# First stack of the prologue in two halves of the tokens, with index transposes and V tiles between the fills

## The diff under test

The vector bias is loaded first and cut ahead of the row statistics, and the presetting of ks (which the stack needs) moves behind the first projection. The first stack is fetched in two halves of the tokens: the first half (twelve copies on SP) once two quarters of the parts are stored, the second half once all are stored, six copies on SP and six on ACT. Four fills that read only the first half come first. The index transposes, now in the three sc banks instead of the ring, come one by one behind seven of the fills, and the two V tiles behind the second and third fill of group 1. The body is not changed.

```diff
--- before.py
+++ after.py
@@ -123,6 +123,8 @@
         groups = range(1, NG + 2 if nxt else NG)
         return [(g, f) for g in groups for f in range(NF) if fill_unit(g, f) == u]
 
+    FIRST = [4, 5, len(FILLS) + 4, len(FILLS) + 5]
+    FIRST += [f for f in range(NF) if f not in FIRST]
     EARLY = [f for f in range(NF) if fill_unit(1, f) < 0]
 
     NPER = NU // 2
@@ -208,8 +210,9 @@
         return first + [job for job in place_jobs(carry, nxt)[p] if job[0] not in NO_BANK] + second
 
 
-    START_TURNS = turns(sum([pair_uses(0, f) for f in range(NF)], []) + [("N", 0)] + [("V", t) for t in range(EARLY_V)]
-                        + sum([pair_uses(1, f) for f in EARLY], []))
+    EARLY_JOBS = {1: ("V", 0), 2: ("V", 1)}
+    START_TURNS = turns(sum([pair_uses(0, f) for f in FIRST], []) + [("N", 0)]
+                        + sum([pair_uses(1, f) + ([EARLY_JOBS[f]] if f in EARLY_JOBS else []) for f in EARLY], []))
     TAIL_TURNS = dict(zip(TAIL, (0, 1, 2, 0)))
     BODY_TURNS = {(carry, nxt): turns([use for p in range(NP) for use in period_uses(p, carry, nxt)] + TAIL)
                   for carry, nxt in ((False, True), (True, True), (True, False))}
@@ -340,7 +343,7 @@
         p1_ready, steps_made, scale_ready = sem("p1_ready"), sem("steps_made"), sem("scale_ready")
         parts_ready, parts_stored = sem("parts_ready"), sem("parts_stored")
         stack_ready = [sem(f"stack_ready{g}") for g in range(NG)]
-        stack_free = sem("stack_free")
+        stack_free, stack_early = sem("stack_free"), sem("stack_early")
         fill_ready = sem("fill_ready")
         mcut_ready, mcutT_ready = sem("mcut_ready"), sem("mcutT_ready")
         shift_ready = sem("shift_ready")
@@ -399,16 +402,28 @@
         YB = [RING[1], RING[2]]
         TB = [ov[:, :], RING[0]]
 
+        def stack_pieces(g, rows, which=(0, 1)):
+
+            p0, pieces = (g % 2) * (GH * HD), []
+            for i in which:
+                dst, half, terms = ((qs[g], g // 2, Q_PART), (ks[g], 2 + g // 2, K_PART))[i]
+                for j, part in enumerate(terms):
+                    heads = parts_dram[part, half, p0:p0 + GH * HD, rows].rearrange("(h e d) s -> e d h s", e=2, d=HD)
+                    for par in range(2):
+                        r = HALF * par + HD * j
+                        pieces.append((dst[r:r + HD, :, rows], heads[par]))
+            return pieces
+
         block = ctx.enter_context(nc.Block())
 
 
         @block.sync
         def _(sp):
             n = Tally(sp)
+            sp.dma_start(bias_row[:, 0:3 * D], b_qkv.partition_broadcast(3)).then_inc(bias_in, 16)
+            sp.dma_start(bias_row[:, 3 * D:], b_out.partition_broadcast(3)).then_inc(bias_in, 16)
             for i in range(RT // 2):
                 sp.dma_start(xin[:, 2 * i:2 * i + 2, :], x_rows[0][:, 2 * i:2 * i + 2, :]).then_inc(x_first[i], 16)
-            sp.dma_start(bias_row[:, 0:3 * D], b_qkv.partition_broadcast(3)).then_inc(bias_in, 16)
-            sp.dma_start(bias_row[:, 3 * D:], b_out.partition_broadcast(3)).then_inc(bias_in, 16)
             sp.dma_start(w_stage, w_qkv.rearrange("(k p) n -> p k n", p=P)).then_inc(weights_in, 16)
             sp.dma_start(lnw[:, 0:D], q_ln_w.partition_broadcast(P)).then_inc(consts_in, 16)
             sp.dma_start(lnw[:, D:], k_ln_w.partition_broadcast(P)).then_inc(consts_in, 16)
@@ -419,25 +434,20 @@
             sp.dma_start(wout_stage, w_out.rearrange("(k p) n -> p k n", p=P)).then_inc(wout_in, 16)
             sp.dma_start(lut_sb[:, :], lut.partition_broadcast(P)).then_inc(consts_in, 16)
 
-            def parts_out(quarters):
+            def parts_out(quarters, all_in=0):
 
                 for i in quarters:
                     sp.wait_ge(parts_ready, n(parts_ready))
                     cols = slice(i * S // 4, (i + 1) * S // 4)
                     sp.dma_start(parts_dram[:, :, :, cols].rearrange("i a p s -> p i a s"),
                                  parts[:, :, :, cols]).then_inc(parts_stored, 16)
-                if 3 in quarters:
-                    sp.wait_ge(parts_stored, n(parts_stored, 4 * 16))
-
-            def stack(g):
-
-                p0 = (g % 2) * (GH * HD)
-                for dst, half, terms in ((qs[g], g // 2, Q_PART), (ks[g], 2 + g // 2, K_PART)):
-                    for j, part in enumerate(terms):
-                        heads = parts_dram[part, half, p0:p0 + GH * HD, :].rearrange("(h e d) s -> e d h s", e=2, d=HD)
-                        for par in range(2):
-                            r = HALF * par + HD * j
-                            sp.dma_start(dst[r:r + HD, :, :], heads[par]).then_inc(stack_ready[g], 16)
+                if all_in:
+                    sp.wait_ge(parts_stored, n(parts_stored, all_in * 16))
+
+            def stack(g, rows=slice(0, S)):
+
+                for to, part in stack_pieces(g, rows):
+                    sp.dma_start(to, part).then_inc(stack_ready[g], 16)
 
             def shift(g):
 
@@ -454,9 +464,15 @@
                 sp.dma_start(x2_dram[bass.ds(r0 + t * P, P), :], x2t[:, t % 2, :]).then_inc(x2_stored[t % 2], 16)
 
             sp.sem_inc(stack_free, 1)
-            parts_out(range(4))
+            early, late = slice(0, S // 2), slice(S // 2, S)
+            parts_out((0, 1), 2)
             sp.wait_ge(steps_made, 1)
-            for g in range(NG - 1):
+            for to, part in stack_pieces(0, early):
+                sp.dma_start(to, part).then_inc(stack_early, 16)
+            parts_out((2, 3), 2)
+            for to, part in stack_pieces(0, late, (0,)):
+                sp.dma_start(to, part).then_inc(stack_ready[0], 16)
+            for g in range(1, NG - 1):
                 stack(g)
             shift(0)
 
@@ -481,7 +497,7 @@
                 shift(2)
                 if nxt:
                     sp.wait_ge(stack_free, n(stack_free))
-                    parts_out((2, 3))
+                    parts_out((2, 3), 4)
                     stack(0)
                 shift(3)
                 if nxt:
@@ -663,13 +679,17 @@
             act.wait_ge(wout_in, 16)
             nc.scalar.copy(woh[:, :, :], wout_stage).then_inc(w_hi, 1)
 
+            act.wait_ge(parts_stored, 4 * 16)
+            act.wait_ge(steps_made, 1)
+            for to, part in stack_pieces(0, slice(S // 2, S), (1,)):
+                act.dma_start(to, part).then_inc(stack_ready[0], 16)
             act.wait_ge(idx_padded, 1)
             for seq, (parts0, rows, to, _) in enumerate(IDX_BANKS):
                 act.wait_ge(idx_bank, seq + 1)
                 for p0 in parts0:
                     for c0, at, cols in to:
                         last = nc.scalar.copy(idxT[p0:p0 + rows, c0:c0 + cols],
-                                              PROLOGUE[seq % 4].bitcast(BF16)[p0:p0 + rows, at:at + cols])
+                                              scf[:, seq % NSC, :].bitcast(BF16)[p0:p0 + rows, at:at + cols])
                 last.then_inc(idx_bank_free, 1)
             act.wait_ge(vaug_made, 1)
             banks.turns = START_TURNS
@@ -776,11 +796,6 @@
             nc.vector.memset(bias[:, :], 0.0)
             nc.vector.memset(key_rows[:, :, :], 0.0)
             nc.vector.memset(later_b[:, :, :], MASKED)
-            nc.vector.memset(ks_all[:, :, :, :].rearrange("p g h s -> p (g h s)").bitcast(F32), STEP_PAIR).then_inc(steps_made, 1)
-            nc.vector.memset(mfull[:, :], LEAST)
-            for k in range(KD):
-                nc.vector.memset(idxT[:, gate_at(k, OC - 1):gate_at(k, OC - 1) + P], -1.0)
-            nc.vector.memset(idxT[:, DOWN0 + (OC - 1) * D:], -1.0).then_inc(idx_padded, 1)
             def rows_var(m):
 
                 own()
@@ -871,9 +886,6 @@
                 signal(mcutT_ready)
 
 
-            dve.sem_inc(xn_free, 2)
-            for i in range(RT // 2):
-                batch_stats(i, True)
             dve.wait_ge(bias_in, 16 * 2)
             nc.vector.tensor_copy(bias_cut[:, 0, :], bias_row[:, :])
             own()
@@ -883,8 +895,16 @@
             own()
             nc.vector.tensor_tensor(bias_cut[:, 2, :], bias_rest[:, :], bias_cut[:, 1, :],
                                     ALU.subtract).then_inc(bias_cut_ready, 1)
+            dve.sem_inc(xn_free, 2)
+            for i in range(RT // 2):
+                batch_stats(i, True)
+            nc.vector.memset(mfull[:, :], LEAST)
+            for k in range(KD):
+                nc.vector.memset(idxT[:, gate_at(k, OC - 1):gate_at(k, OC - 1) + P], -1.0)
+            nc.vector.memset(idxT[:, DOWN0 + (OC - 1) * D:], -1.0).then_inc(idx_padded, 1)
             norm_tile(0)
             norm_tile(1)
+
             def weights_of_norms():
 
                 dve.wait_ge(consts_in, 16 * 3)
@@ -919,6 +939,8 @@
                     banks.of(kind, t)
                     if t + 2 < RT:
                         norm_tile(t + 2)
+                    if t == 0:
```

(37 more changed lines are left out.)

## What the kernel has to compute

```python
def attn(x):                       # x = layernorm(x) of 4 x 1024 x 256
    q, k, v = split(x @ w_qkv + b_qkv)
    q, k = rmsnorm(q, q_ln_w), rmsnorm(k, k_ln_w)          # over all 256
    probs = softmax(where(causal, q @ k.T / sqrt(16), min))  # 16 heads
    return (probs @ v) @ w_out + b_out
def ffn(x):                        # x = layernorm(x)
    gate, up = x @ lut[gate_idx].T, x @ lut[up_idx].T
    return (silu(gate) * up) @ lut[down_idx].T
x = x + attn(layernorm(x)); x = x + ffn(layernorm(x))
```

## Where the time went without the edit

| what | value |
|---|---|
| median of 3 runs | 875.71 us |
| the profiled execution: time, span | 878.63 us, 876.8 us |
| mean granted TensorE clock | 0.959 |
| busy share of the span: PE, DVE, ACT, POOL | 85%, 83%, 59%, 28% |
| a store of a quarter of parts (512 KB), issue to landing | 3.2 us |
| a stack copy (64 KB), issue to landing | 2.2 us |

### Its profile

How to read it: one execution, slowest core, us unless ns; L and a number is a source line. 1 busy time by engine, 2 the same in 40 slices (tenths; PEclk the granted TensorE clock), 3 DMA queues, 4 the chain that set the end, 5 groups by cost and what they waited for, 6 DMA issues and landing times.

```text
span 876.8 us, 19899 instructions
## 1 busy us (share of the span) xinstructions
PE 744.0 (85%) x7366; PEld 472.6 (54%) x7366; DVE 724.2 (83%) x2189; ACT 521.6 (59%) x1054; POOL 243.5 (28%) x246
## 2 busy tenths in 40 slices
PE   2744798888889888888988888988888999999998
PEld 1522454433555443355544435643346888888887
DVE  7748889999998999899899999889963677666665
ACT  1720578787767878777788887788995112121111
POOL 4510245454344445433444543100000000000000
PEclk9955799999999999899999999999999999999999
DMA  6150200122240011314001222400011101111100
GB/s 205 49 140 24 79 3 25 50 62 76 60 121 3 25 50 53 93 53 115 9 25 34 69 80 66 122 3 3 2 38 61 36 26 41 45 49 48 49 25 24
DMA packets 53051, 46.94 MB, mean 54 GB/s; under 512 B 7542, under 2 KB 46297, under 8 KB 52956
## 3 DMA queue, kind: packets, MB, share of 16 engines
q1 hardware_dynamic: 51244, 43.57, 17.1%
q10 hardware_dynamic: 1712, 2.11, 0.7%
HBM read 28.61 MB, written 16.78 MB: 52 GB/s over the span
## 4 chain that ended last, share of the span: by engine, by line
PE 40%; DVE 39%; ACT 14%; issue 3%; DMA 2%; ACTq 1%; SPq 0%; POOL 0%; DVEq 0%; POOLq 0%
DVE maxj L850 12%; DVE mfull L854 10%; ACT probs L730 9%; PE sc L1267 9%; PE ov L1353 6%; PE mx L1408 5%; PE mx L1143 5%; DVE picked L1064 4%; PE sc L1195 3%; PE mx L1168 3%; PE mx L1267 2%; PE sc L1190 2%; DMA xin<-in_L_attn_x_dram 2%; DVE xnT L976 1%; DVE parts L835 1%
## 5 line engine op out<-in xcount | busy, mean ns | idle before, releaser
L730 ACT ACTIVATE probs<-sc,escale 128x512 f32<-128x512 f32 (+1 forms) x640 | 379.0, 649 | 73.3 <-PE sc L1195 63.7
L599 POOL TENSOR_TENSOR wlook<-wlook,picked 128x484 f32<-128x484 f32 x144 | 177.9, 1242 | 258.1 <-DVE picked L1064 257.6
L850 DVE CUSTOM_DVE_ANT_0 maxj<-mx,causal 128x128 bf16<-128x128 f32 (+3 forms) x512 | 219.0, 484 | 10.9 <-PE mx L1168 9.1
L854 DVE TENSOR_REDUCE mfull<-mx 128x1 f32<-128x512 f32 x256 | 162.5, 682 | 31.4 <-PE mx L1168 31.1
L1353 PE MATMUL ov<-probs,vaug 128*32 128x256 f32 (+1 forms) x2560 | 161.7, 371 | 0.0
L1168 PE MATMUL mx<-ks,qs 48*128 48x512 f16 (+3 forms) x768 | 117.3, 342 | 50.2 <-DVE mfull L854 23.8
L1195 PE MATMUL sc<-qs,ks 50*128 50x256 f16 (+1 forms) x1280 | 119.2, 264 | 28.0 <-ACT probs L730 27.4
L1353 PEld LDWEIGHTS ov<-probs,vaug 128*32 128x32 f32 x2560 | 67.6, 110 | 69.6 <-issue 42.0
L545 POOL TENSOR_TENSOR rstd<-var,minus_half 128x4 f32<-128x4 f32 (+1 forms) x12 | 16.3, 1355 | 293.2 <-DVE var L790 293.2
L684 ACT ACTIVATE probs<-sc 128x512 f32<-128x512 f32 x40 | 23.9, 598 | 119.4 <-PE sc L1267 85.2
L1195 PEld LDWEIGHTS sc<-qs,ks 50*128 50x128 f16 x1280 | 47.6, 95 | 84.3 <-ACT probs L730 65.7
(11 more groups left out here) (147 smaller groups left out, 1260.9 us busy)
## 6 DMA issues: line engine op xcount, KB each, us to landing
parts_scratch<-parts SPq DMA_DIRECT2D x16, 512.0 KB, 3.2
qs<-parts_scratch SPq DMA_DIRECT2D x96, 64.0 KB, 2.2
ks<-parts_scratch SPq DMA_DIRECT2D x96, 64.0 KB, 2.2
xres<-in_L_attn_x_dram SPq DMA_DIRECT2D x32, 128.0 KB, 2.3
x_scratch<-x2t SPq DMA_DIRECT2D x32, 128.0 KB, 1.8
xin<-x_scratch SPq DMA_DIRECT2D x8, 512.0 KB, 3.9
out_dram<-x2t SPq DMA_DIRECT2D x32, 128.0 KB, 1.8
xin<-in_L_attn_x_dram SPq DMA_DIRECT2D x3, 1024.0 KB, 6.9
```

The costliest lines, as they stand in the source:

```text
L599: nc.gpsimd.tensor_tensor(w, w, picked[:, step % 2, 0:LW], ALU.add).then_inc(picked_free, 1)
L730: nc.scalar.activation(probs[:, u % NPROBS, par * HP:(par + 1) * HP, 0:w], sc_bank(u, par)[:, :, 0:w], ACT.Exp, scale=escale[:, 0:1]).then ...
L850: last = nc.vector.tensor_tensor_reduce(out=maxj[:, k, col:col + w], in0=src, in1=causal[:, BANK - w:], scale=1.0, scalar=LEAST, op0=ALU.a ...
L854: last = nc.vector.reduce_max(mfull[:, at], src, AX_X)
```

## Forecast, written ahead of the run

The prediction took DVE's row maxima, waiting for data, as the prologue's longest job. Terms of 5 + 2 - 1.5 + 2.5 + 0.5 = 8.5 us gained, with the body merely shifting, gave 867.5 us, range 862.5 to 873.

## Timing with the edit

Faster: a run takes 1.0% less time than it did.

| | before | after |
|---|---|---|
| median (range), 5 runs each | 877.09 us (875.03 to 878.56) | 867.51 us (867.30 to 868.18) |
| the profiled execution: time, span | 878.63, 876.8 us | 867.36, 865.5 us |
| mean granted TensorE clock of that execution | 0.959 | 0.970 |
| first QK projection starts | 17.97 us | 15.88 us |
| last T tile is split | 46.71 us | 44.66 us |

The ratio is 0.9897, 95% interval 0.9875 to 0.9919.

The account below looks back on a forecast made before the run.

Parts of the forecast that it names:

- the mechanism named first: Prologue: four fills needing only the first half of the tokens run in DVE's gap before the stack lands; 5 us.
- the sum of 8.5 us: Prologue terms together: 5 + 2 - 1.5 + 2.5 + 0.5 us gained; the body behind should simply shift.
- Early fills: Prologue, DVE's gap before the stack: the eight parts of four fills run there, 5 us off the chain.
- The start: Start of the program: bias copy comes early, presetting of ks falls into a DVE wait; 0.5 us gained.
- A faster second half through two queues: First stack's late half: six copies on each of two queues instead of twelve on one; 2 us gained.
- the store that queues behind the early copies: First stack's fetch: the third quarter's store queues behind the early copies; named as a reservation within the 2 us term.
- Index transposes between fills: Prologue fills: transposes leave the chain, but PE becomes slightly slower than DVE between fills; 1.5 us given back.
- V tiles between fills: Before group 1's fills: two V projections held the first fill; between fills most is hidden, 2.5 us gained.
- The clock rival of the forecast: Body: other gaps keep PE at 1.2 GHz some 20 us, costing about 10 us; slower kernel's chance 0.06.
- The 880 us named for it: Whole kernel: ends near 880 us if PE stays at 1.2 GHz some 20 us into the body.

## Looking back

### Why the prediction was right, and where its terms were not

The kernel came out at 867.51 us where 867.5 was forecast, and the mechanism named first is the main cause: four fills that need only the first half of the tokens now run while the second half is on its way. With PE made to wait for the second half before any fill, the body began 4.74 us later, out of a lead of 7.65 us in all (the first output copy came at 97.84 us before and 90.19 after). DVE was idle for the whole 9 us before the stack landed, and after the change busy 7.30 of the last 7.5, 5.3 of them with these fills. With the stack fetched whole on two queues, and so without early fills, the body began 6.60 us later and the gain in time was gone (ratio to before 1.0008).

But the sum of 8.5 us held because its misses offset each other. Term by term:

- Early fills, 5 us forecast: 4.74 us measured.
- The start, 0.5 us forecast: 2.04 us, as putting the old start back showed. The forecast took the earlier bias copy for a small thing because other waits would follow; but with the bias in place the first QK projection started at 15.88 instead of 17.97 us, and the constant that DVE writes to ks, 3.47 us, which had stood ahead of the row statistics, went behind the first projection. Most of it falls there into a wait of DVE's, as forecast, but not all: the chain passes it, and DVE's next work, whose input was ready at 20.86 us, began at 21.52. The lead was still 2.05 us at the last T tile. The two moves were not tried apart.
- A faster second half through two queues, 2 us forecast: 0.2 us. From the last T tile's split to PE's next step it was 11.3 us before and 11.1 after. The fetch did become shorter, 4.7 us from the landing of the last store to PE's next step instead of 8.0, but the last store landed 6.4 us after the split instead of 3.3. The forecast had named the store that queues behind the early copies, but gave it no price of its own. The last store, its data ready at 44.66 us, was issued at 46.06 behind the twelve early copies and the third quarter's store, and took 4.98 us instead of 3.2. The late issue comes from the halving, the longer store does not: with the stack fetched whole the store was issued at 44.80 and still took 4.91 us; why it did is open. Half-size copies need the second queue: with the second half issued by SP alone the body began 2.55 us later. With full-size copies on both queues the fetch took 7.6 us from the first issue to the last landing, against 8.0 on one queue before, but SP had gone on to the next group's copies meanwhile. The Trainium skill, DMA: Bandwidth & Descriptors, section "Issuing engines are not separate DMA queues", says that starting copies from several engines saves only the time to start them, since all run on the same DMA engines. This case agrees in that the second queue helped the half-size copies, which one queue started at only 70 GB/s (32 KB each 0.47 us), and hardly the full-size ones, with the next group's copies beside them.
- Index transposes between fills, 1.5 us forecast as lost: nothing. A fill and six transposes took PE 1.23 us even at half clock, and DVE needed as much for a fill, so the late fourteen fills ran at DVE's pace: 17.86 us (56.36 to 74.22), or 1.28 us each, as before (22.9 us for all eighteen, 1.27 each).
- V tiles between fills, 2.5 us forecast: 0.1 us, the step that failed most. With the V tiles put back ahead of the fills, the way from the maxima's transpose to the first output copy took 15.19 us instead of 15.12. What the V tiles had hidden was the copy of the shift rows: PE came to the first scores sooner, stood there until that copy landed at 81.22 us, and the fourth fill behind the scores came late (DVE idle 1.86 us). With the scores moved one fill back the body began 0.94 us sooner. The V tiles ahead of the fills and the scores one fill back were not tried together.

The forecast had read that DVE began its next maxima only after the V tiles; it did not ask which wait would end last once they were out of the way.

Terms as measured: 4.7 + 2.0 + 0.1, and 0.8 us left for the rest, against a lead of 7.65 us. The time fell by somewhat more in the first comparison (9.6 us between medians; 8.2 against the 25 later runs of the kernel before). In the two profiled executions the lead grew from 7.65 us at the first of 64 output copies to 13.2 at the twenty-eighth and was 11.3 at the last. Its largest steps lie where the kernel before shows a granted clock of 0.52 to 0.85 and the kernel after 1.00. In other runs of nearly the same program such drops appeared too (0.50 from 348 to 353 us with the scores moved one fill back), so they are not put down to the change. But all five runs of the changed kernel show a mean clock of 0.968 to 0.970, and the later ones of the kernel before 0.957 to 0.968, so a part of the change in it is not excluded. What brings the drops about was not tried. The clock rival of the forecast, a body kept at 1.2 GHz for 20 us more, did not come: TensorE was at half clock from 45 to 80 us in both kernels, and its first 5 us at full clock behind that came at 95 us in the kernel after, at 100 in the one before. The 880 us named for it was also not the forecast's own sum: 10 us on 867.5 are 877.5.

### What to carry to other kernels

Splitting a transfer pays by what the idle engine can do with the first half, and by the bytes that are no longer behind the last dependency; a second queue paid here where the rate of issue limited (32 KB copies), and was not shown to pay for copies twice that size. When work is taken out of the way of a consumer, look for the next wait in the same in-order queue (here a copy that had been hidden) before counting its duration as gain. And when an early stage shortens, measure at a landmark just behind it, since the whole time carries what the clock does later.

### What was not expected of the hardware

In the changed kernel POOL's memset of wlook comes earlier and meets DVE's copies of small tables. The first copy, of 64x128 bf16, took 3.52 us and ended as the memset ended:

```profile
44.88 3.94 POOL L597 MEMSET wlook<- 128x4608 f32 x1 [2.87 <-PEq L1240]
45.34 3.52 DVE L949 COPY later_a<-later 64x128 bf16<-64x128 bf16 x1
...
48.87 0.19 DVE L950 COPY later_a<-later 64x128 bf16<-64x128 bf16 x1
```

Before, with the memset behind it, the same copy took 0.19 us:

```profile
47.44 0.19 DVE L927 COPY later_a<-later 64x128 bf16<-64x128 bf16 x1
```

The Trainium skill, SBUF — State Buffer, section "Who interferes with whom", tells of one pair of ports that VectorE's copies can use and share with GpSimd, and that whoever comes first keeps for its whole instruction. This trace agrees, with 3.52 against 0.19 us. It cost little here: PE had done the first two fills by 49.2 us and DVE took them from 50.11, and ended all four early fills at 55.4 us, just before PE could go on with the second half at 55.72.
